# First attention of a two-layer kernel: the softmax denominators of four-block units from a sum that GpSimd makes

**Profiler page.** One profiled execution on the slowest core, in us unless ns is written; L12 is line 12 of the kernel. 1 busy time (PEld: TensorE's weight loads), 2 busy tenths in 40 slices (PEclk: granted clock), 3 DMA queues, 4 the chain that ended last, 5 costly groups with the idle time before them and its releaser, 6 DMA issues.

```text
span 1801.8 us, 81094 instructions
## 1 busy us (share of the span) xinstructions
PE 1600.2 (89%) x37004; PEld 1255.2 (70%) x37004; DVE 1049.0 (58%) x2151; ACT 701.0 (39%) x1135; POOL 849.0 (47%) x802
## 2 busy tenths in 40 slices
PE   6889999999999989888987898998988898978993
PEld 4557676767666767687965676776766776768993
DVE  4657565656587855537426566666665666545334
ACT  2333444444444434354532343333433343334441
POOL 2556565656565558446766072432324242015552
PEclk9999999999999999999988999999999999989996
DMA  9800100001010101053444343324141313026876
GB/s 308 268 19 3 37 33 34 36 32 38 20 43 26 44 28 51 27 148 40 108 54 63 77 76 65 84 45 96 43 86 43 84 48 87 16 75 171 232 226 191
DMA packets 111663, 144.26 MB, mean 80 GB/s; under 512 B 14454, under 2 KB 82682, under 8 KB 110089
## 3 DMA queue, kind: packets, MB, share of 16 engines
q1 hardware_dynamic: 90712, 119.26, 24.2%
q0 software_dynamic: 15808, 16.93, 5.0%
q10 hardware_dynamic: 4800, 2.89, 0.6%
HBM read 91.70 MB, written 54.07 MB: 81 GB/s over the span
## 4 chain that ended last, share of the span: by engine, by line
PE 65%; DVE 18%; issue 5%; ACT 5%; POOL 4%; DMA 1%; POOLq 0%; SPq 0%; ACTq 0%; DVEq 0%
PE psum L1229 61%; DVE colmax L1975 4%; ACT prob L1685 2%; DVE colmax L2084 2%; DVE rowmax L1982 2%; DVE ctx_sum L1987 2%; ACT arena L1702 1%; PE psum L1563 1%; DVE arena L1907 1%; PE psum L1297 1%; DVE rowmax L2092 1%; POOL rope_a L2272 1%; POOL rope_b L2274 1%; DVE prob L2026 1%; PE psum L1305 1%
## 5 line engine op out<-in xcount | busy, mean ns | idle before, releaser
L1229 PE MATMUL psum<-arena 128*32 128x32 f32 (+8 forms) x10296 | 574.1, 252 | 31.9 <-issue 21.0
L1229 PEld LDWEIGHTS psum<-arena 128*32 128x32 f32 (+3 forms) x10296 | 450.8, 127 | 112.1 <-issue 67.3
L1702 ACT ACTIVATE arena<-psum 128x1024 f32<-128x1024 f32 (+1 forms) x192 | 169.4, 882 | 315.9 <-PE psum L1229 315.7
L1229 PE MATMUL psum<-prob,ffw 128*32 128x128 f32 x5120 | 205.4, 278 | 11.4 <-DVE rowmax L1982 8.3
L1975 DVE TENSOR_REDUCE colmax<-psum 128x512 bf16<-128x2048 f32 (+2 forms) x96 | 168.5, 1755 | 76.2 <-PE psum L1229 76.2
L2084 DVE TENSOR_REDUCE colmax<-psum 128x256 bf16<-128x768 f32 (+2 forms) x160 | 178.3, 1114 | 57.2 <-PE psum L1229 54.5
L1717 ACT COPY ctx_sum<-psum 128x384 f32<-128x384 f32 x128 | 61.3, 479 | 378.2 <-PE psum L1229 372.3
L2327 POOL TENSOR_TENSOR arena<-ctx_sum 128x256 f32<-128x256 f32 x128 | 93.9, 734 | 223.3 <-DVE ctx_sum L1987 216.5
L1987 DVE RECIPROCAL ctx_sum<-ctx_sum 128x128 f32<-128x128 f32 x128 | 120.9, 945 | 117.5 <-ACT ctx_sum L1717 116.0
L2092 DVE TENSOR_REDUCE rowmax<-psum 128x2 bf16<-128x256 f32 (+1 forms) x192 | 97.9, 510 | 142.1 <-PE psum L1229 141.1
L1229 PEld LDWEIGHTS psum<-prob,ffw 128*32 128x32 f32 x5120 | 138.9, 111 | 56.2 <-DVE rowmax L1982 34.3
(11 more groups left out here) (248 smaller groups left out, 2510.6 us busy)
## 6 DMA issues: line engine op xcount, KB each, us to landing
sent<-in_empty SPq DMA_DIRECT2D x9, 2112.0 KB, 41.4
raw<-rope_b SPq DMA_DIRECT2D x120, 128.0 KB
arena<-in_down_pack SPq DMA_DIRECT2D x39, 320.0 KB, 3.5
arena<-qk_parts SPq DMA_DIRECT2D x96, 128.0 KB
arena<-in_up_pack SPq DMA_DIRECT2D x39, 258.0 KB, 3.2
q_copies<-arena SPq DMA_DIRECT2D x32, 256.0 KB
prob<-q_copies SPq DMA_DIRECT2D x128, 64.0 KB, 3.6
qk_parts<-arena SPq DMA_DIRECT2D x16, 384.0 KB, 4.4
```

The costliest lines, as they stand in the source:

```text
L1229: return pe.matmul(o, lhsT, rhs, start=start, stop=stop, skip_group_check=True)
L1702: act.activation(probs_of(i)[:, :, h0 * P:(h0 + nh) * P], slot(n)[:, 0:(i + 1) * W].rearrange("p (j c) -> p j c", c=W), ACT.Exp, scale=HD1 ...
```

**Starting point.**

- median of 3 runs: 1806.32 us (1803.39 to 1806.8)
- profiled execution, its own time: 1803.62 us
- its span in the profile: 1801.8 us
- TensorE busy: 1600.2 us (89%)
- VectorE busy: 1049.0 us (58%)
- GpSimd busy: 849.0 us (47%), 802 instructions
- ones products, first attention: x2560, 272/273/421 ns min/median/max
- busy in 350 to 500 us, one stretch of the first attention: TensorE 141.58, VectorE 90.64, ScalarE 60.92, GpSimd 84.65 of 150 us
- busy in 640 to 770 us, its last stretch: TensorE 118.11, VectorE 73.78, ScalarE 50.92, GpSimd 78.41 of 130 us

**Task.**

```python
scores = jnp.einsum('bkgqd,bkpd->bkgqp', qg, k) * scale
scores = jnp.where(causal, scores, jnp.float32(-1e+30))
probs = jax.nn.softmax(scores, axis=-1)
out = jnp.einsum('bkgqp,bkpd->bkgqd', probs, v).reshape(b, H, s, D)
```

**Patch.** For units with `i` = 3 the ones products leave the loop over key blocks. GpSimd adds the four probability blocks (two heads a row of `z`, 256 columns in all) in three adds, each on 128 x 256 f32, in a new step `summed` that comes right behind `late` of the unit before; TensorE, after all value products of the unit, waits for it and multiplies the ones once for each head. The sum lies in a part of `ctx_sum` that the first attention does not use.

```diff
+        prob_sum = ctx_sum[:, 1, 0, :].rearrange("p (z c) -> p z c", z=2)
...
                 if n:
                     late(st[n - 1])
+                if u["i"] == NT - 1:
+                    summed_of[n] = add("summed", pool=NT - 1, u=u)
                 for f in late_side.get(n, []):
                     f()
...
+                        summed = i == NT - 1
                         for j in range(i + 1):
-                            for c in range(3):
+                            for c in range(2 if summed else 3):
                                 for h in range(GRP):
                                     d0 = HD0 * (2 * m + h // 2) + QUAD * c
                                     ins = mm(psum[QUAD * h:QUAD * (h + 1), CTX, c * P:(c + 1) * P],
                                              v0[b % 2][:, j, d0:d0 + QUAD] if c < 2 else ones_col[:, :],
                                              prob_of(u)[:, h // 2, j, h % 2 * P:(h % 2 + 1) * P], start=(j + c == 0))
+                        if summed:
+                            w.wait_ge(pool_done, summed_of[n].pool)
+                            for h in range(GRP):
+                                ins = mm(psum[QUAD * h:QUAD * (h + 1), CTX, 2 * P:3 * P], ones_col[:, :],
+                                         prob_sum[:, h // 2, h % 2 * P:(h % 2 + 1) * P], False)
                         ins.then_inc(ctx_full, 1)
...
+                    elif k == "summed":
+                        u = s["u"]
+                        n = u["n"]
+                        blocks = prob_of(u)
+                        w.wait_ge(prob_ready, n + 1)
+                        w.wait_ge(ctx_full, n - 3)
+                        chain.mark(pool.tensor_tensor(prob_sum, blocks[:, :, 0, :], blocks[:, :, 1, :], ALU.add))
+                        for j in range(2, NT):
+                            chain.wait()
+                            chain.mark(pool.tensor_tensor(prob_sum, prob_sum, blocks[:, :, j, :], ALU.add))
```

More of the change, by code:

```diff
@@ L504, in build @@
         projected, rotated, value_of, out_of, routed, late_of, late_at = {}, {}, {}, {}, {}, {}, {}
-        cm_at, cm_counts = {}, {"v": 0, "a": 0}
+        cm_at, cm_counts, summed_of = {}, {"v": 0, "a": 0}, {}
         units = []
@@ L988, in build @@
         UNITS = B * NU
-        POOL_KINDS = ("stat", "project", "rotated", "late", "v_constants", "q_zero", "copies", "qk_parts")
+        POOL_KINDS = ("stat", "project", "rotated", "late", "summed", "v_constants", "q_zero", "copies", "qk_parts")
         d_ident, d_c, d_wmod, d_x0, d_x, d_w0, d_wo, d_w1, d_first, d_zero, d_router, d_fill, d_table2 = (
```

**Estimate beforehand.** TensorE was taken to bound the first attention, 88 to 95% busy. Rotary-projection units +2.4 us, value-projection units -5.5 us and delayed statistics +8 us summed to +5 us, so 1811 us; range 1797 to 1824 us, slower 0.56.

**After the run.** New time over old: 1.0343, so slower.

The changed kernel takes 1866.37 us (median of 9 runs, 1855.95 to 1876.65) against 1803.71 us for the kernel before (10 runs): a ratio of 1.0343, 95% interval 1.0311 to 1.0375. It is slower by 62.7 us where 1811 us were forecast, and outside the stated range.

A forecast was written before the change was run, and what follows sets the result against it.

The forecast's parts named there:

- The removal: First attention, four-block units: three ones groups a unit fewer on TensorE, 0.69 us, 22 us over 32 units, if TensorE never waits.
- That add has the sum's size, 0.72 us; three with gaps make 2.3 us.: GpSimd's sum after the previous unit's normalization: its three adds, each sized like an add there, stand complete at 259.85.
- Units followed by a rotary projection: About 24 of 32 units: TensorE waits for GpSimd's sum, a loss of 0.1 us each, +2.4 us.
- Units whose start value projections hold up: 8 units where value projections delay TensorE: the sum is ready in time, 0.69 us gained each, -5.5 us.
- late statistics: Fourteenth unit of a batch: GpSimd's 2.3 us delay the reciprocal root, VectorE idles 1.1 us before centering; seven batches, +8 us.

**Why the prediction was wrong.**

Forecast was a loss of 5 us, to 1811 us; measured was a loss of 62.7 us, 1866.4 us. The main cause: TensorE waits for a sum that GpSimd finishes too late. In the changed kernel TensorE stands for 55.6 us in 30 of the 32 four-block units. The sum takes 3.95 us, because each of its three adds works on 128 x 512 f32 and takes 1.27 us, and it starts only behind the rotary adds and the normalization of the unit before. With the same sum put ahead of those in GpSimd's queue, so that it starts as the exponential ends, the loss was 5.7 us in place of 62.7 (1806.3 us against 1800.65 before); with adds of half the columns it was 9.2 us (1809.9 us).

- **The removal: three of four groups of ones products go, 0.69 us a unit, 22 us.** Right. The removal alone, with no sum made or waited for, made the kernel 21.0 us faster, and TensorE's busy time 20.6 us shorter.
- **"That add has the sum's size, 0.72 us; three with gaps make 2.3 us."** This is the step that failed. The length of GpSimd's sum was taken from the normalization, whose instruction works on 128 x 256; a block of probabilities of four heads is 128 x 512. The adds took 1.27 us each, and the sum 3.95 us. Units followed by a rotary projection, about 24, were to end 0.1 us later than before; in the one shown TensorE waited 3.0 us. Units whose start value projections hold up, the other 8, were to gain 0.69 us each; in the one shown TensorE waited 0.71 us. The mechanism was right and the term mis-sized: the forecast implies waits of 0.65 us in 24 units, 16 us, and with adds of 256 columns the matmuls waited 13.6 us in 17 units.
- **Luck in the near hit at the size it had assumed.** With the adds at 256 columns the kernel took 1809.9 us, but its loss was 9.2 us, not 5. Against the removal alone its first attention had 17.5 us more idle time of TensorE and 10.6 us more busy time for the same products. The forecast had nothing for the second, and too much for the late statistics (below).
- **What the wrong size hid.** A sum 1.65 us longer in 32 units is 53 us, as much as the loss shrank when the adds were halved (62.7 to 9.2 us). Not all of it acts directly. In the unit with the 3.0 us wait, the normalization ahead of the sum was itself 0.9 us late: its reciprocal was done at 269.84, and it started at 270.74, behind a rotary add that had stood 2.1 us for a transfer. The chain that ended last runs through GpSimd's queue and that transfer without a break from 255.06 to the sum's end. GpSimd's share of the chain that ended last rose from 4% to 20%.
- **The clock.** It was left out of the forecast. The mean granted clock in the first attention fell from 0.99 to 0.96, and TensorE was busy 675.6 us where the removal alone had 651.8: 24 us more for the same products. After the wait of 3.0 us it ran at 1.2 GHz for 3.4 us, and the products right behind the sum ran at the lower clock in 8 of the 32 units. By idle time and busy time the loss adds up against the kernel before: +60.6 us idle and +3.2 us busy make the stretch's +63.8 us. But this is an account, not a cause shown: with 1.4 us of extra products put ahead of the wait in 24 units, TensorE's mean clock rose to 0.98 and the ratio to before was 1.0348 in place of 1.0343. What the lower clock costs by itself stays open.
- **Late statistics: "VectorE stands idle 1.1 us, and behind its centering comes the column maximum", seven batches, +8 us.** The place was right. VectorE's wait was sized right for adds of 256 columns: with those on the chip it was 11.2 us where it was 2.6, so 8.6 us more. But TensorE's wait was another, for the centered rows that it transposes, and it was only 3.3 us there. With adds of 512 columns the cost was larger. With such adds alone, waited for by nobody, the kernel was 28.7 us slower: VectorE waited 19.6 us for the reciprocal root, and TensorE 12.5 us for the centered rows, and the granted clock was 0.50 behind one such wait. With adds alone in all such units but the thirteenth of each batch, the one ahead of those statistics, 4.3 us were left. In the changed kernel itself this cost seems mostly hidden: TensorE, already late, waited only 2.9 us for those rows. It came back (8.2 us) when the sum was put first. That is the likely reason why the early sum gives 1806 us and not 1780, but no run tested it on that kernel.
- **Not additive.** The removal alone is -21 us and the adds alone +28.7 us, 8 us together, and the change is +62.7 us; the wait for the sum makes up the difference, and probably takes the place of part of the late statistics.

**What to carry to other kernels.**

Take the size of a new operation from the access pattern that it reads, all its dimensions multiplied out, and not from a neighbour that looks alike; here a factor of two in columns was the difference between 0.5% and 3.4% of loss. When work goes from the engine that sets the pace to one with idle time, ask when its result is ready and not how busy that engine is: GpSimd was 47% busy, and the same sum cost 57 us more behind the rotary adds and the normalization than ahead of them. Then look at what comes next in that engine's queue, above all at short steps on which two other engines wait, as here the statistics.

**What the runs showed of the hardware.**

- GpSimd's f32 add of two operands took 0.73 us on 128 x 256 and 1.27 us on 128 x 512: 0.54 us more for 256 more columns. An estimate from these two is 2.1 ns a column and about 0.2 us that does not depend on size. The Trainium skill, "GPSIMD Engine Reference", section 3.1, gives 4497 ns for such an add on 2048 columns, by which an estimate is 2.2 ns a column; the rows here agree.
- One unit's wait of 3.0 us on TensorE was followed by 3.4 us at 0.50 of the clock, so that eight ones products took 0.66 us in place of 0.40. A wait of 0.71 us left them at 0.43 us. Waits of about 2.2 us were followed by the lower clock in some units and not in others.
- GpSimd's adds in SBUF did not slow a reduction of VectorE that reads PSUM. In the kernel with the sum put first, 31 of the 32 reductions of 128 x 1536 (three key blocks) ran beside such an add, and they took 1758 ns in the mean, as in the kernel before. In the changed kernel itself only one such reduction, and none of the four-block ones, ran beside an add.
